# Outputs of both query halves in one PSUM bank, score maxima of two heads in one reduction, and outputs loaded ahead of the last group

### Which function is being tuned?

```python
def ffn(x):                                     # x: (4, 1024, 128)
    gate = einsum('bsd,ed->bse', x, gate_w) + gate_b
    _, idx = top_k(gate, 2)
    counts = zeros(8).at[idx.reshape(-1)].add(1.0)      # over all tokens
    expert_out = relu(einsum('bsd,ehd->bseh', x, expert_w) + expert_b)
    return einsum('bseh,e->bsh', expert_out, counts) / idx.size

def attn(x):
    q, k, v = ...                               # through latents of 64, half of q and k rotated
    scores = einsum('bhqd,bhkd->bhqk', q, k) / sqrt(8)
    att = softmax(where(causal, scores, -inf))
    return einsum('bhqk,bhkd->bhqd', att, v).merged_heads @ Wc

x = x + 0.5 * ffn(layernorm(x))
x = x + attn(layernorm(x))
x = x + 0.5 * ffn(layernorm(x))
```

### What was edited?

The outputs of both query halves of a head share one bank: a head's 32 output rows hold the first half of the queries in rows 0 to 15 and the second half in rows 16 to 31, by value weights padded to 48 columns of which one or the other 32 are used. One copy of 512 columns takes them out, and one load of the sums and one store of the outputs per group replace four and four. The maxima units go to two pairs of banks, one bank for each of two heads, and one reduction takes 1024 columns. The slots keep a ring of three banks. The outputs of batches 0 to 2 are loaded in groups 11 to 13 into buffers of their own, and their products with `Wc` stand in earlier slots of the last group. After it, the front runs for batches 0 to 2 before the outputs of batch 3, and for batch 3 alone behind them; the search for the two best experts is done for batches 0 to 2 and for batch 3 apart.

```diff
-OUTPUT_SLOTS = ((9, 11), (20, 22), (31, 33))
+OUTPUT_SLOTS = ((5, 9), (13, 17), (21, 25))
+PAIR_BANKS = (4, 6)
...
-        y_ps = bank[0:2]
-        st_ps = bank[2:5]
+        y_ps = bank[0]
+        out_ps = bank[0:2]
+        st_ps = bank[1:4]
...
-        v_st = [sb(f"v_st{r}", [P, KT, HG, HROW]) for r in range(N_RING)]
+        v_st = [sb(f"v_st{r}", [P, KT, HG, VPAD]) for r in range(2)]
...
 (sync)
-                for j in range(HG):
-                    sp.dma_start(den[j * HROW:(j + 1) * HROW, :], ...)
-                for j in range(HG):
-                    sp.dma_start(y_dram[ds(n, 1), j, :, :]..., y_sb[r][j * HROW:j * HROW + DH, :])
+                sp.dma_start(den[:], y_sb[r][DH:P:HALF_ROW, :].rearrange("a (k e) -> a k e", e=DEN_W))
+                sp.dma_start(y_dram[n], y_sb[r][:])
...
-                if last == 0:
-                    outputs_written((B - 1) * G)
-                    load_outputs(0)
...
-                if last == 0:
-                    for it in range(1, B - 1):
-                        load_outputs(it)
+                if 1 < last < B + 1:
+                    outputs_written(n)
+                    load_outputs(B - last)
...
 (vector)
             def maxima_unit(n, i):
+                if i % 2 == 0:
+                    return
...
-                v.wait_ge(unit_ready, N_UNIT * n + i + 1)
-                ins = nc.vector.tensor_reduce(pmax[:, j, qt:pieces[-1][0] + 1:step, c:c + 1],
-                                              work[w][:].rearrange("p (a t) -> p a t", t=tiles * P), AX.X, ALU.max)
+                v.wait_ge(unit_ready, N_PAIR * n + pair + 1)
+                ins = nc.vector.tensor_reduce(pmax[:, j:j + 2, qt:pieces[-1][0] + 1:step, c:c + 1],
+                                              banks[:, first_bank:first_bank + 2, :].rearrange(
+                                                  "p b (a t) -> p b a t", t=tiles * P), AX.X, ALU.max)
...
                 if last:
                     for it in range(B - 1):
                         divide_outputs(it)
+                    for it in range(B - 1):
+                        add_outputs(it, work)
                         if it == 0:
                             invert(n - 1)
-                        add_outputs(it, work)
...
-            for it in range(B):
-                if it == B - 2:
-                    divide_outputs(B - 1)
-                    add_outputs(B - 1, y_ps)
-                    v.wait_ge(means_ready[2], B)
+            for it in range(B - 1):
                 for p in range(2):
                     normalize(2, it, p)
                 if it == 0:
                     invert(N_GROUP - 1)
-            add_gate_biases(2)
+            divide_outputs(B - 1)
+            add_outputs(B - 1, out_ps)
+            v.wait_ge(means_ready[2], B)
+            for p in range(2):
+                normalize(2, B - 1, p)
+            best_two(2, slice(0, (B - 1) * KT))
+            best_two(2, slice((B - 1) * KT, N_TILE))
             expert_weights(2)
...
 (tensor)
             def maxima_unit(n, i):
-                w, r = i % N_RING, n % N_RING
+                r, pair = n % N_RING, i // 2
+                dst = bank[PAIR_BANKS[pair % 2] + j % 2]
-                atleast(pe, unit_used, N_UNIT * n + i + 1 - N_RING)
+                if i % 2 == 0:
+                    atleast(pe, unit_used, N_PAIR * n + pair - 1)
...
-                ins.then_inc(unit_ready, 1)
+                if i % 2:
+                    ins.then_inc(unit_ready, 1)
...
             def values(n, r, b, i):
...
-                if b < 2:
-                    atleast(pe, y_copied, 2 * n - 1 + b)
+                    atleast(pe, y_copied, n)
                 kt, q, w, col = PARTS[b][i]
+                place = HALF_ROW * (1 - q // CH)
                 for j in range(HG):
-                    ins = nc.tensor.matmul(y_ps[q // CH][j * HROW:(j + 1) * HROW, q % CH:q % CH + w],
-                                           v_st[r][:, kt, j, :], prob[:, (HG * b + j) % N_PBUF, col:col + w],
-                                           start=(kt == 0 and i == 0), stop=False, skip_group_check=True)
+                    ins = nc.tensor.matmul(y_ps[j * HROW:(j + 1) * HROW, q % CH:q % CH + w],
+                                           v_st[n % 2][:, kt, j, place:place + HROW],
+                                           prob[:, (HG * b + j) % N_PBUF, col:col + w],
+                                           start=(b == 0 and i == 0), stop=False, skip_group_check=True)
...
-            ffn_front(2, 0, B - 2)
+            ffn_front(2, 0, B - 1)
             for p in range(2):
-                output_products(B - 1, p, y_ps)
-            ffn_front(2, B - 2, B)
+                output_products(B - 1, p, out_ps)
+            ffn_front(2, B - 1, B)
```

More of the change, by code:

```diff
@@ L61 @@
 N_RING = 3
+N_ST = 3
 N_PARTS = 3
+HALF_ROW = HROW // 2
+VPAD = HROW + HALF_ROW
 KINDS = [[(0, 0, CH)], [(0, CH, CH)]]
@@ L92 @@
 LAG = 2 * HG
-Y_COPY_SLOTS = (3, LAG - 1)
+Y_COPY_SLOT = LAG - 2
 PARTS = []
@@ L126 @@
 N_UNIT = len(SCORE_UNITS)
+N_PAIR = N_UNIT // 2
+PAIR_BANKS = (4, 6)
 HALF_ENDS = [i for i, (j, pieces) in enumerate(SCORE_UNITS) if pieces == [(4, 0, 4)] and j % 2 == 0]
@@ L195, in build @@
         bank = [banks[:, i, :] for i in range(8)]
-        y_ps = bank[0:2]
-        st_ps = bank[2:5]
+        y_ps = bank[0]
+        out_ps = bank[0:2]
+        st_ps = bank[1:4]
         work = bank[5:8]
         qk_ps = [bank[i][:] for i in (2, 3, 4)]
-        gate_ps = bank[4]
+        counts_ps = bank[2]
         turned_ps = [bank[2], bank[7]]
+        gate_ps = {0: [bank[4]] * B, 2: [bank[4]] * (B - 1) + [bank[3]]}
         xnt_ps = bank[0:2]
@@ L260, in build @@
         m_parts = [sb(f"m_parts{h}", [4 * KT, P], BF16) for h in range(2)]
[L261 to L269, removed]
+        y_sb = [sb(f"y_sb{r}", [P, CH]) for r in range(N_RING)]
+        xn_second = [xnt_all[:, n * CH:(n + 1) * CH].rearrange("p (t c) -> p t c", c=C) for n in range(2 * PAIRS)]
+        y_t = [[xnt_all[:, b * T + p * CH:b * T + (p + 1) * CH] for p in range(2)] for b in range(B)]
+        ews_flat = ews[:].rearrange("p e c -> p (e c)")
+        rec_t = [[acc[p][:] for p in range(2)], [ews_flat[:, p * CH:(p + 1) * CH] for p in range(2)],
+                 [xnt[p][:] for p in range(2)], [acc[p][:] for p in range(2)]]
         parts_dram = nc.dram_tensor("parts_dram", [B, 2, 3, 2, L, T], BF16, kind="Internal").ap()
-        y_dram = nc.dram_tensor("y_dram", [N_GROUP, HG, DH, T], F32, kind="Internal").ap()
+        y_dram = nc.dram_tensor("y_dram", [N_GROUP, P, CH], F32, kind="Internal").ap()
         rec_dram = nc.dram_tensor("rec_dram", [N_GROUP, HG, T], F32, kind="Internal").ap()
@@ L341, in build @@
         m_loaded = sem("m_loaded")
-        y_loaded = sem2("y_loaded")
+        y_loaded = [[sem(f"y_loaded{b}_{p}") for p in range(2)] for b in range(B)]
         y_norm = sem2("y_norm")
@@ L348, in build @@
         start_at_one = []
-        for pair in (v_ready, v_used, y_loaded, y_norm, y_written, attn_ready, attn_added):
+        for pair in (v_ready, v_used, y_norm, y_written, attn_ready, attn_added):
             start_at_one += pair
@@ L387, in _ @@
                 sp.dma_start(mask[HALF_ROWS:P], mask[0:HALF_ROWS]).then_inc(mask_copied, 16)
-            sp.wait_ge(stack_init, 12)
+            sp.wait_ge(stack_init, 10)
             def store_parts(it, first, last):
@@ L425, in store_y @@
             def store_y(n, r):
-                sp.wait_ge(y_copied, 2 * n + 2)
+                sp.wait_ge(y_copied, n + 1)
                 apart(sp, sp_passed)
                 atleast(sp, rec_ready, n)
-                for j in range(HG):
-                    sp.dma_start(den[j * HROW:(j + 1) * HROW, :],
-                                 y_sb[r][j * HROW + DH:j * HROW + DH + 1, :].rearrange(
-                                     "a (k e) -> a k e", e=DEN_W)).then_inc(den_loaded, 16)
-                for j in range(HG):
-                    sp.dma_start(y_dram[ds(n, 1), j, :, :].rearrange("a r t -> (a r) t"),
-                                 y_sb[r][j * HROW:j * HROW + DH, :]).then_inc(y_written[r], 16)
+                sp.dma_start(den[:], y_sb[r][DH:P:HALF_ROW, :].rearrange("a (k e) -> a k e", e=DEN_W)).then_inc(
+                    den_loaded, 16)
+                sp.dma_start(y_dram[n], y_sb[r][:]).then_inc(y_written[r], 16)
             def store_reciprocals(n):
@@ L442, in store_reciprocals @@
                              rec[:]).then_inc(rec_written, 16)
-            y_rows = y_dram.rearrange("(b g) j r t -> b (g j r) t", b=B)
+            y_rows = y_dram.rearrange("(b g) (j h r) t -> b (g j) h r t", b=B, h=2, r=HALF_ROW)
             rec_rows = rec_dram.rearrange("(b g) j t -> b (g j) t", b=B)
@@ L450, in outputs_written @@
                 for r in range(N_RING):
-                    reached(sp, y_written[r], 16 * HG * len(range(r, groups, N_RING)))
```

(105 more changed lines are left out.)

5 lines of the change are left out of this document (2 added, 3 removed).

### What does the profiler show before the change?

One profiled execution on the slowest core, in us unless ns is written; L12 is line 12 of the kernel. 1 busy time (PEld: TensorE's weight loads), 2 busy tenths in 40 slices (PEclk: granted clock), 3 DMA queues, 4 the chain that ended last, 5 costly groups with the idle time before them and its releaser, 6 DMA issues.

```text
span 646.5 us, 14100 instructions
## 1 busy us (share of the span) xinstructions
PE 594.3 (92%) x5320; PEld 273.5 (42%) x5320; DVE 538.6 (83%) x1137; ACT 394.5 (61%) x783; POOL 190.3 (29%) x310
## 2 busy tenths in 40 slices
PE   1989998979999999999999999999999988559995
PEld 0445444633444444444444444444444343324442
DVE  6667987799899999999999999999999446545775
ACT  1700136830588888988988888898898946230000
POOL 4203585960122222222222222222222214100121
PEclk9979999985699999999999999999999988978999
DMA  9200000548201211211111121121110231200111
GB/s 281 57 1 1 1 1 0 124 119 224 75 25 39 60 37 29 60 46 25 54 53 37 37 60 41 26 60 46 27 52 12 69 110 39 70 0 16 34 32 49
DMA packets 28741, 34.40 MB, mean 53 GB/s; under 512 B 9985, under 2 KB 19969, under 8 KB 28673
## 3 DMA queue, kind: packets, MB, share of 16 engines
q1 hardware_dynamic: 28672, 33.50, 18.9%
HBM read 22.11 MB, written 10.75 MB: 51 GB/s over the span
## 4 chain that ended last, share of the span: by engine, by line
PE 77%; SPq 7%; DVE 6%; DMA 4%; ACT 2%; issue 2%; POOL 1%; POOLq 0%; DVEq 0%; ACTq 0%
PE banks L1230 24%; PE banks L1212 18%; PE banks L1118 18%; PE banks L1198 9%; SPq L398 3%; SPq L407 2%; PE banks L1194 2%; PE banks L1068 2%; PE banks L1061 1%; DMA acc<-rec_dram 1%; PE banks L1241 1%; PE banks L1181 1%; DVE pmax L981 1%; DVE stats L802 1%; DMA den<-y_sb 1%
## 5 line engine op out<-in xcount | busy, mean ns | idle before, releaser
L981 DVE TENSOR_REDUCE pmax<-banks 128x1 f32<-128x512 f32 (+2 forms) x576 | 350.0, 680 | 12.1 <-PE banks L1198 11.9
L768 ACT ACTIVATE prob<-banks 128x512 f32<-128x512 f32 x576 | 312.1, 606 | 57.8 <-PE banks L1212 51.0
L1198 PE MATMUL banks<-stack_k,stack_q 48*128 48x128 bf16 (+2 forms) x1280 | 195.4, 272 | 1.4 <-DVE pmax L981 1.4
L1212 PE MATMUL banks<-stack_q,stack_k 50*128 50x512 bf16 (+3 forms) x768 | 190.4, 332 | 0.9 <-DMA stack_q<-m_parts 0.7
L1230 PE MATMUL banks<-prob,v_st 128*32 128x256 f32 (+2 forms) x2304 | 184.9, 393 | 0.5 <-POOL prob L633 0.5
L633 POOL TENSOR_SCALAR_AFFINE_SELECT prob<-prob 128x512 f32<-128x512 f32 x128 | 80.2, 645 | 212.3 <-ACT prob L768 212.2
L1118 PE MATMUL banks<-ews,xnt_all 128*128 128x512 f32 x256 | 113.9, 607 | 2.8 <-DVE ews L878 2.8
L1212 PEld LDWEIGHTS banks<-stack_q,stack_k 50*128 50x128 bf16 x768 | 56.7, 94 | 131.2 <-ACT prob L768 109.2
L1198 PEld LDWEIGHTS banks<-stack_k,stack_q 48*128 48x128 bf16 x1280 | 87.5, 96 | 22.2 <-DVE pmax L981 13.0
L1118 PEld LDWEIGHTS banks<-ews,xnt_all 128*128 128x128 f32 x256 | 49.7, 195 | 64.7 <-issue 63.3
L921 DVE SCALAR_TENSOR_TENSOR x_sb<-banks,x_sb 128x512 f32<-128x512 f32 x64 | 43.8, 684 | 32.2 <-PE banks L1118 32.2
(11 more groups left out here) (102 smaller groups left out, 393.4 us busy)
## 6 DMA issues: line engine op xcount, KB each, us to landing
stack_q<-parts_dram SPq DMA_DIRECT2D x32, 96.0 KB
stack_k<-parts_dram SPq DMA_DIRECT2D x32, 96.0 KB
parts_dram<-parts SPq DMA_DIRECT2D x3, 768.0 KB, 5.9
parts_dram<-parts SPq DMA_DIRECT2D x9, 256.0 KB, 6.3
x_sb<-x SPq DMA_DIRECT2D x4, 512.0 KB, 6.1
stack_q<-parts_dram SPq DMA_DIRECT2D x32, 64.0 KB
stack_k<-parts_dram SPq DMA_DIRECT2D x32, 64.0 KB
y_dram<-y_sb SPq DMA_DIRECT2D x64, 32.0 KB
```

The costliest lines, as they stand in the source:

```text
L768: nc.scalar.activation(prob[:, s % N_PBUF, :], st_ps[index % N_RING][:], ACT.Exp, scale=SCALE).then_inc(exp_done, 1)
L981: ins = nc.vector.tensor_reduce(pmax[:, j, qt:pieces[-1][0] + 1:step, c:c + 1], work[w][:].rearrange("p (a t) -> p a t", t=tiles * P), AX. ...
L1198: ins = nc.tensor.matmul(work[w][:, col:col + tiles * P], stack_q[r][rows, j // 2, qt * P:(qt + 1) * P], stack_k[r][rows, j // 2, k0 * P:( ...
L1212: ins = nc.tensor.matmul(st_ps[index % N_RING][:, col:col + w], stack_k[r][rows, j // 2, kt * P:(kt + 1) * P], stack_q[r][rows, j // 2, q: ...
```

### What were the times without the change?

| | before |
|---|---|
| median of 3 runs | 650.51 us (648.52 to 652.36) |
| the profiled execution | 648.27 us, its span 646.5 us |
| PE busy | 594.3 us, 92% |
| DVE busy | 538.6 us, 83% |
| ACT busy | 394.5 us, 61% |
| POOL busy | 190.3 us, 29% |
| mean granted TensorE clock | 0.948 of full speed |

### What happened to the run time?

Change in run time: +5.0%.

The changed kernel takes 684.27 us (median of 4 runs, 683.65 to 684.89) against 650.41 us before: a ratio of 1.0503, with a 95% interval of 1.0478 to 1.0528. It is 34 us slower; the forecast was 637 us.

What follows compares the result with a forecast made beforehand. VectorE and TensorE nearly balanced in the attention loop, so neither alone sets the pace; 3 us from the loop plus 3.5, 4 and 3 us at the end sum to 13.5 us saved, giving 637 us, range 625 to 648 us.

Steps and rivals of the forecast that it cites:

- near balance: Attention loop: VectorE reduces without pause, 0.616 us per 512-column unit, waiting for TensorE only behind masked units, 2.7 us in 100.
- The gain of the larger reduction: Attention loop: 1.14 us instead of 1.23 us per pair, 0.09 us saved, 26 us in 16 groups if VectorE alone set the pace.
- the pace of the hand-over: Attention loop: reduction, refill about 1.11 us and two hand-offs make 2.4 to 2.5 us per two pairs; gain 3 us.
- The way to a slower kernel: Attention loop: late masked refills idle VectorE 0.45 us at four pairs per group, TensorE stalls; 669 us; slower by over 0.5%: 0.09.
- The end: After the attention loop and in its last group: early loads, smaller front and smaller gate together save 10.5 us.
- the early loads: Last group: loading outputs early takes out a wait of 3.54 us, saving 3.5 us.
- The search for the two best experts: Gate at the end: thirteen operations of about 0.45 us on 64 columns instead of 256, saving 3 us.
- The smaller front behind the last output: After the last attention output: front for one batch instead of two, half saved less the third batch's addition, 4 us.
- The single copy and the fewer stores: Output copy and stores: off the path, counted as nothing.

### Why was the prediction wrong?

The main cause of the 34 us is that the maxima banks are handed over in whole pairs. With this alone undone (the same four banks, given to VectorE one by one and reduced in 576 reductions of 512 columns) the kernel took 643.8 us instead of 684.3 us, and the attention loop 359.3 us instead of 400.1 us, as before the change (359.1 us, with three single banks instead of four). The output bank that both query halves share is not the cause: TensorE's idle time before the value products is 1.0 us in the whole of the changed kernel.

How it costs is shown by the waits. In the changed kernel VectorE waits 58.2 us for TensorE, 140 times, and with single banks 9.6 us, 20 times. A reduction that had to wait does not overlap the one before it either, which loses another 0.08 us: some 10 us for 120 times. The larger reduction gives back 15.6 us. That makes 48.6 + 10 - 15.6 = 43 us, near the 40.5 us measured. The same sum for the two kernels without the mask products (which hide later keys in four of a group's eighteen pairs) makes 37 us from 45.7 us in 122 waits and 2.8 us in 3, and 37.8 us were measured. It is no proof, since it does not come out everywhere: with the maxima units two slots further ahead it gives 16 us of 33.0 us, since the profile lists only 34.7 us of VectorE's 46.7 us of idle time there as waits for TensorE.

While one pair is reduced TensorE can fill only the other one, and it gets to the second half of a pair only after what stands between the halves in its order. The refill, from the moment the banks are free to the start of their reduction, took 1.35 us for a plain pair and 1.99 us for a masked one in the stretches read, against a pace of 1.14 us of which VectorE is capable.

Point by point:

- That VectorE and TensorE are in near balance was right: 9.6 to 11.9 us of waiting with banks handed over singly.
- The gain of the larger reduction, put at 0.09 us for a pair and 26 us at most, was mis-sized. The 1.14 us forecast for 1024 columns is what was measured, by luck: 0.616 us for 512 columns was too long and 1.03 ns for each further column too short (0.598 us and 1.06 ns were measured). Five reductions of 512 columns in 3.08 us were read as 0.616 us each; the records overlap, so the last one's length of 0.68 us has to come off first, and (3.08 - 0.68) / 4 is 0.600 us. The fixed part saved is 0.054 us for a pair, 15.6 us in all.
- The step that failed is the pace of the hand-over: reduction, refill and hand-offs of 2.4 to 2.5 us for two pairs, "close to the old pace", with 0.2 us per group gained. Two pairs took 2.63 us, and 3.27 us where one was masked. The refill was taken as 1.11 us, TensorE's beat when it runs freely. It is 1.35 us, and 1.99 us for masked pairs, because value products (0.57 us and more), a score product and the second unit all follow one another inside it. The loop became 41.0 us longer, about 2.6 us for each of 16 groups, where 3 us less were forecast.
- The way to a slower kernel that the prediction named, at 669 us, saw half of the loss: it put 0.45 us of idle VectorE on each of the four masked pairs of a group, and 0.46 us were measured there, but as much again, 28 of 58 us, stands before the other fourteen pairs. The masks are not the whole reason for the wait before their pairs: without any mask product the kernel still took 670.6 us; those products cost 13.7 us with pairs and 11.0 us with single banks. The value products between the two units of a pair cost 12.8 to 20.3 us: with the lead of the maxima units over the slots changed from 10 to 11, which puts them behind the pair, it took 664.0 us, and with 12, which puts them between again, 676.8 us. Once they were out of the way, the masks did cost more: without them the lead of 11 gave 641.6 us. Why a lead of 12 is 7.4 us better than 10 is open, and that figure is one execution.
- The end was right in direction and too large: 10.5 us forecast, 5.3 us measured. Up to the last exponential it is 2.4 us shorter, for the 3.5 us forecast for the early loads; that the loads are the reason is argued from the wait that left the chain, not tried alone. The search for the two best experts on a quarter of the tokens takes 4.0 us instead of 6.6 us up to the sum of the counts, 2.6 us less, near the 3 forecast. The smaller front behind the last output gave 3.6 us (6.9 us for 10.5), but 3.4 us were given back, so that of the 4 us forecast 0.2 us are left. The products of the last batch with `Wc` end 18.9 us after the last exponential instead of 17.2 us: before, they waited for their load (its second half divided at 558.2 us and multiplied from 558.27 us); now the outputs are divided by 595.9 us, and the products wait until 598.78 us for the front of three batches that stands before them. From their end to the next transposes it is 6.4 us instead of 4.7 us: in that gap a power on GpSimd keeps the chain for 1.73 us, with no other batch left to fill it.
- The single copy and the fewer stores, put at nothing because off the path, were on it at the end: from the start of the copy to the divided outputs it took 14.0 us before (544.20 to 558.2 us) and 12.1 us now (583.83 to 595.9 us), and the 1.9 us are hidden behind the front of three batches.

The Trainium skill, page "VectorE: DVE Perf Modes", section "The TRN2 errata — SBUF-src ops pay a fixed extra latency per instruction", gives a VectorE instruction that reads PSUM 120 cycles and one cycle for each element at 0.96 GHz: 0.658 us for 512 columns and 1.192 us for 1024. The durations of single records here, 0.68 and 1.22 us, agree within 4%. As an estimate from that page two small reductions less one large one would save 0.125 us; back to back 0.054 us were measured, so for a full queue the measurement decides.

### What carries over to other kernels?

Before two buffers are joined into one larger hand-over, walk through the producer's instructions in their order from the moment when the buffers come free to the moment when the consumer may start, and count all that stands between the halves; with two such buffers this refill has to fit into one turn of the consumer. A fixed cost that is read from single durations is too large where the consumer's instructions overlap: take the distance between starts in a stretch without a pause. A sum of listed waits is a lower bound: gaps too short to be listed, and the overlap that each wait undoes, come on top. And a control that takes the same work out of the other variant (here the mask products, 11.0 us with single banks and 13.7 us with pairs) keeps a plain cost from being read as an effect of the change.

### What was not expected of the hardware?

- Reductions from PSUM of 0.68 us and 1.22 us follow one another on VectorE every 0.598 us and 1.142 us: of a record's length, 0.08 us is hidden behind the next one.
- TensorE's busy share hardly shows a wait: from 300 to 400 us it is 99.70 us before and 97.50 us after, while the loop became 11% longer. VectorE's share, 97.06 us against 85.61 us, and the waits of the weight loads tell of it.
